# Second attention of a four-layer block: four stack buffers, distances issued one tile sooner, two layer norms in one factor

## The diff under test

The four stacks get a buffer each, and all four are built in the even period. A period's first distance step goes ahead of the values of tile 4 instead of tile 5, and the later ones follow. The semaphore between logarithm and bound is dropped, with the drain on ScalarE that raised it; the bound now waits for the ring slot that the logarithm releases. The factor 0.25 of the query lengths moves into constants of the key stacks. The two layer norms become one factor, `1 / sqrt(var (1 + eps) + eps^2)`, and GpSimd adds the first one's result to X by a multiply and a subtract for each tile.

```diff
         for m in range(TB):
-            if m == TB - 3:
+            if m == TB - 4:
                 out += aux + ahead[:1]
                 aux = []
-            elif m > TB - 3:
-                out += ahead[m - TB + 3:m - TB + 4]
+            elif m > TB - 4:
+                out += ahead[m - TB + 4:m - TB + 5]
             else:
                 out += aux[:1]
                 aux = aux[1:]
             out += [("values", j, m)]
-        return out + ahead[3:]
+        return out + ahead[4:]
...
-        qs = sb("qs", [P, TB, 2 * KC])
-        ks = sb("ks", [P, TB, 2 * KC])
+        stacks = sb("stacks", [P, len(STACKS), TB, 2 * KC])
...
-        oTT = sb("oTT", [P, DC, QC])
+        oTT = xn[:, 0:TILES, :].rearrange("p (c t) d -> p c (t d)", c=DC)
...
-                def root(n):
-
-                    pool.wait_ge(s_var, n + 1)
-                    pool.tensor_tensor(rstd[:], vpe[:], c["half"][:, 0:TB], ALU.pow).then_inc(s_rstd, 1)
+                def roots(b):
+
+                    pool.wait_ge(s_var, b + 1)
+                    if b:
+                        pool.wait_ge(s_xn, b)
+                    pool.tensor_tensor(both[:], var2[:], c["half"][:, 0:TB], ALU.pow).then_inc(s_both, 1)
+                    pool.tensor_tensor(rstd[:], var1[:], c["half"][:, 0:TB], ALU.pow)
...
 
                     xs = X[:, b * TB:(b + 1) * TB, :]
-                    pool.wait_ge(s_x1, b + 1)
-                    pool.tensor_tensor(xs, xs, xn[:], ALU.add)
+                    pool.drain()
+                    pool.tensor_scalar(grow[:], rstd[:], 1.0, None, ALU.add)
+                    pool.tensor_tensor(drop[:], rstd[:], mv[:, :, 0], ALU.mult)
+                    pool.drain()
+                    pool.wait_ge(s_xn, b + 1)
+                    for t in range(TB):
+                        pool.tensor_scalar(tile(b, t), tile(b, t), grow[:, t:t + 1], drop[:, t:t + 1], ALU.mult, ALU.subtract)
                     pool.drain()
...
                     norm = len2[:, :, heads, side:side + 1]
-                    st = (ks if side else qs)[:].rearrange("p t (h n) -> p t h n", h=2)
+                    st = stacks[:, i].rearrange("p t (h n) -> p t h n", h=2)
                     hi2, lo, at = (DH, 2 * DH, 3 * DH + 2) if side else (2 * DH, DH, 3 * DH)
                     pool.wait_ge(s_len, 2 * n + 2)
-                    if n or e:
-
-                        pool.wait_ge(s_qkT, len(STACKS) * n + i - 1)
+                    if n:
+
+                        pool.wait_ge(s_qkT, len(STACKS) * (n - 1) + i + 1)
...
+                for i, (e, side) in enumerate(STACKS):
+                    for h in range(2):
+                        at = h * KC + 3 * DH + (0 if side else 2)
+                        pool.memset(stacks[:, i, :, at:at + 2], 0.25 if side else 1.0)
                 pool.memset(vg[:, :, :, :, DH:DH + 1], 1.0)
                 pool.drain().then_inc(s_init, 1)
-                root(0)
+                roots(0)
+                for i in range(len(STACKS)):
+                    build(0, i)
...
                 residual(0)
-                root(1)
-                for i in range(len(STACKS)):
-                    build(0, i)
                 for j in range(PERIODS):
                     b, p = divmod(j, TB)
                     n = j // 2 + 1
-                    for i in range(2):
-                        if n < UNITS:
-                            build(n, 2 * (j % 2) + i)
+                    if j % 2 == 0 and n < UNITS:
+                        for i in range(len(STACKS)):
+                            build(n, i)
                     if b + 1 < B:
                         if p == 1:
-                            root(2 * b + 2)
-                        if p == 2:
+                            roots(b + 1)
+                        if p == 3:
                             residual(b + 1)
-                            root(2 * b + 3)
...
-                def moments(b, again):
-
-                    if not again:
-                        dve.wait_ge(s_x[b], 16)
+                def moments(b):
+
+                    dve.wait_ge(s_x[b], 16)
+                    if b:
+                        dve.wait_ge(s_xadd, b)
                     for t in range(TB):
-                        v.bn_stats(stats[:, t, :], xn[:, t, :] if again else tile(b, t))
+                        v.bn_stats(stats[:, t, :], tile(b, t))
                     dve.drain()
                     for t in range(TB):
                         v.bn_aggr(mv[:, t, :], stats[:, t, :])
                     dve.drain()
-                    v.tensor_scalar(vpe[:], mv[:, :, 1], LN_EPS, None, ALU.add).then_inc(s_var, 1)
-
...
+                    v.tensor_scalar(var2[:], mv[:, :, 1], 1.0 + LN_EPS, LN_EPS * LN_EPS, ALU.mult, ALU.add)
+                    v.tensor_scalar(var1[:], mv[:, :, 1], LN_EPS, None, ALU.add)
+                    dve.drain().then_inc(s_var, 1)
+
+                def normalise(b):
+
+                    dve.wait_ge(s_both, b + 1)
+                    if b:
                         dve.wait_ge(s_xnT, 2 * b)
                     for t in range(TB):
-                        v.tensor_scalar(xn[:, t, :], xn[:, t, :] if again else tile(b, t), mv[:, t, 0:1],
-                                        rstd[:, t:t + 1], ALU.subtract, ALU.mult)
-                    dve.drain().then_inc(s_xn if again else s_x1, 1)
+                        last = v.tensor_scalar(xn[:, t, :], tile(b, t), mv[:, t, 0:1], both[:, t:t + 1], ALU.subtract, ALU.mult)
+                    last.then_inc(s_xn, 1)
...
                     v.tensor_reduce(mine.rearrange("p t h a -> p (t h a)"),
-                                    square[:].rearrange("p t h a d -> p (t h a) d"), AX_X, ALU.add)
-                    dve.drain()
-                    v.tensor_scalar(mine[:, :, :, 0], mine[:, :, :, 0], 0.25, None, ALU.mult).then_inc(s_len, 1)
+                                    square[:].rearrange("p t h a d -> p (t h a) d"), AX_X, ALU.add).then_inc(s_len, 1)
...
 
-                    dve.wait_ge(s_log, TB * j + m + 1)
+                    R.wait_free(dve, AT["dist", j, m] + PAIRS - 1 + SLOTS, ())
                     v.tensor_scalar(one(m), one(m), LOG_MIN, None, ALU.max).then_inc(s_bound, 1)
...
                                      scale=SHEP_EPS ** -2).then_inc(R.free[(at + pair) % SLOTS], 1)
-                    act.drain().then_inc(s_log, 1)
 
...
-                            last = pe.transpose(slot(n)[:, t * P:(t + 1) * P], (ks if STACKS[x][1] else qs)[:, t, :], ident[:])
+                            last = pe.transpose(slot(n)[:, t * P:(t + 1) * P], stacks[:, x, t, :], ident[:])
```

More of the change, by code:

```diff
@@ L1544, in attention_b @@
         mv = sb("mv", [P, TB, 2])
-        vpe = sb("vpe", [P, TB])
+        var1 = sb("var1", [P, TB])
+        var2 = sb("var2", [P, TB])
         rstd = sb("rstd", [P, TB])
+        both = sb("both", [P, TB])
+        grow = sb("grow", [P, TB])
+        drop = sb("drop", [P, TB])
         xn = sb("xn", [P, TB, D])
@@ L1570, in attention_b @@
         s_var = sem("b_token_variance")
-        s_rstd = sem("b_token_rstd")
-        s_x1 = sem("b_first_layernorm")
+        s_both = sem("b_both_layernorms_rstd")
         s_xadd = sem("b_x_added_up")
@@ L1581, in attention_b @@
         s_qkT = sem("b_stack_transposed")
-        s_log = sem("b_log_distances")
         s_bound = sem("b_log_distances_bounded")
@@ L1657, in _ @@
                 pool.memset(vg[:], 0.0)
-                pool.memset(qs[:], 0.0)
-                pool.memset(ks[:], 0.0)
+                pool.memset(stacks[:], 0.0)
                 pool.drain()
-                for h in range(2):
-                    pool.memset(qs[:, :, h * KC + 3 * DH + 2:h * KC + 3 * DH + 4], 1.0)
-                    pool.memset(ks[:, :, h * KC + 3 * DH:h * KC + 3 * DH + 2], 1.0)
+                for i, (e, side) in enumerate(STACKS):
+                    for h in range(2):
+                        at = h * KC + 3 * DH + (0 if side else 2)
+                        pool.memset(stacks[:, i, :, at:at + 2], 0.25 if side else 1.0)
                 pool.memset(vg[:, :, :, :, DH:DH + 1], 1.0)
                 pool.drain().then_inc(s_init, 1)
-                root(0)
+                roots(0)
+                for i in range(len(STACKS)):
+                    build(0, i)
                 pool.wait_ge(s_w, WLOADS)
                 residual(0)
-                root(1)
-                for i in range(len(STACKS)):
-                    build(0, i)
                 for j in range(PERIODS):
@@ L1782, in add @@
                     xs = X[:, b * TB + x * TILES:b * TB + (x + 1) * TILES, :]
+                    dve.wait_ge(s_xadd, b + 1)
                     R.wait_ready(dve, at, ())
@@ L1787, in _ @@
                 v.memset(qT[:].bitcast(F32), 0.0)
-                moments(0, 0)
+                moments(0)
                 dve.wait_ge(s_w, WLOADS)
@@ L1794, in _ @@
                 dve.drain().then_inc(s_win, 1)
-                normalise(0, 0)
-                moments(0, 1)
```

(7 more changed lines are left out.)

## What the kernel has to compute

```python
x = x + L0_attn_a(layernorm(x));  x = x + L0_ffn(layernorm(x))
x = x + L0_attn_b(layernorm(x));  x = x + L0_ffn(layernorm(x))

def L0_attn_b(X):                       # X is already layernorm(x); 16 heads of 16, batch 4, 1024 tokens
    Xn = (X - mean(X)) / sqrt(var(X) + 1e-5)
    Q, K, V, G = split(Xn @ W_in.T + b_in)
    sq = |q|^2 + |k|^2 - 2 q.k
    W = (1e-4 + sqrt(max(sq, 0))) ** -2
    A = (W / (1e-4 + sum(W))) @ V
    return X + (G * A) @ W_out.T + b_out
```

## Where the time went without the edit

| what | us |
|---|---|
| median of 3 runs | 4295.13 |
| the profiled execution, its time | 4294.21 |
| the profiled execution, its span | 4292.2 |
| busy over the span: PE, DVE, ACT, POOL | 3583.7, 2565.4, 2235.3, 903.8 |
| ACT logarithm (L1853, x512): mean of one; idle before, in all | 1.022; 176.6 |
| ACT sigmoid (L1895, x256): mean of one | 1.897 |
| DVE square (L1813, x256): mean of one | 2.314 |
| DVE bound (L1756, x256): mean of one; idle before, in all | 1.295; 102.2 |
| POOL first copy into a query stack (L1649, x32): mean of one | 2.315 |

### Profiler output for the unedited kernel

The page is one execution under the profiler, slowest core; times in us unless marked ns, Lnnn a source line. Parts: engine busy times, 40 slices in busy tenths (PEclk is TensorE's granted clock), DMA queues, the critical chain, the costliest instruction groups (busy, mean ns, idle before and its releaser), DMA issues. The chain is left out here.

```text
span 4292.2 us, 55940 instructions
## 1 busy us (share of the span) xinstructions
PE 3583.7 (83%) x21924; PEld 2581.6 (60%) x21924; DVE 2565.4 (60%) x3966; ACT 2235.3 (52%) x2873; POOL 903.8 (21%) x883
## 2 busy tenths in 40 slices
PE   5788888888999999995677767766775899999998
PEld 3444454537888899982223323322332788889998
DVE  4555555545443355545988888888887544335554
ACT  2454545554322234434878878878887432224443
POOL 3322212210012101122422321232120001210112
PEclk7999999999999999996777777877777999999999
DMA  3000000001001024321000000000000100102432
GB/s 113 1 1 1 1 1 1 1 1 60 11 26 39 17 75 121 86 55 58 1 1 1 0 1 1 1 1 1 1 0 1 59 11 28 37 17 87 111 85 54
DMA packets 86807, 124.93 MB, mean 29 GB/s; under 512 B 7767, under 2 KB 73257, under 8 KB 86544
## 3 DMA queue, kind: packets, MB, share of 16 engines
q1 hardware_dynamic: 68880, 100.18, 6.8%
q0 software_dynamic: 17664, 21.17, 2.9%
HBM read 85.15 MB, written 42.55 MB: 30 GB/s over the span
## 5 line engine op out<-in xcount | busy, mean ns | idle before, releaser
L1813 DVE TENSOR_TENSOR b_w<-b_w 128x2048 f32<-128x2048 f32 x256 | 584.6, 2314 | 35.9 <-ACT b_w L1895 27.8
L487 DVE TENSOR_REDUCE a_mxp<-a_deep 128x1 f32<-128x512 f32 (+3 forms) x768 | 392.0, 552 | 348.5 <-PE a_deep L667 289.5
L1853 ACT ACTIVATE b_w<-b_ring 128x1024 f32<-128x1024 f32 x512 | 496.4, 1022 | 176.6 <-PE b_ring L1937 145.2
L1925 PE MATMUL b_acc<-b_w,b_vg 128*32 128x512 f32 x2048 | 332.9, 735 | 180.5 <-DVE b_w L1813 180.1
L1895 ACT ACTIVATE b_w<-b_w 128x2048 f32<-128x2048 f32 x256 | 468.0, 1897 | 1.4
L1367 ACT ACTIVATE f1hid<-f1ring 128x512 f32<-128x512 f32 (+2 forms) x256 | 132.3, 517 | 577.5 <-PE f1ring L1447 560.4
L1367 ACT ACTIVATE f2hid<-f2ring 128x512 f32<-128x512 f32 (+2 forms) x256 | 132.4, 517 | 576.7 <-PE f2ring L1447 559.4
L586 ACT ACTIVATE a_prob<-a_wide 128x1024 f32<-128x1024 f32 (+1 forms) x320 | 294.1, 943 | 236.1 <-PE a_wide L697 162.3
L1285 DVE TENSOR_TENSOR f1hid<-f1hid,f1ring 128x512 f32<-128x512 f32 (+2 forms) x256 | 150.1, 587 | 440.4 <-ACT f1hid L1367 440.3
L1285 DVE TENSOR_TENSOR f2hid<-f2hid,f2ring 128x512 f32<-128x512 f32 (+2 forms) x256 | 150.1, 586 | 439.6 <-ACT f2hid L1367 439.5
L1937 PE MATMUL b_ring<-b_qT,b_kT 64*128 64x512 f32 x1024 | 281.7, 581 | 139.8 <-ACT b_w L1853 118.9
(11 more groups left out here) (348 smaller groups left out, 6811.3 us busy)
## 6 DMA issues: line engine op xcount, KB each, us to landing
X<-expert_in SPq DMA_DIRECT2D x16, 650.0 KB, 5.0
expert_in<-a_zeros SPq DMA_DIRECT2D x8, 650.0 KB, 9.7
X<-in_x SPq DMA_DIRECT2D x4, 1024.0 KB, 10.2
x_mid<-X SPq DMA_DIRECT2D x8, 512.0 KB, 3.2
f1raw_x<-in_rd SPq DMA_DIRECT2D x4, 1024.0 KB
f1raw_xf<-in_rg SPq DMA_DIRECT2D x4, 1024.0 KB, 4.9
f1raw_xf<-in_ru SPq DMA_DIRECT2D x4, 1024.0 KB, 7.0
f1raw_g<-in_rg SPq DMA_DIRECT2D x4, 1024.0 KB, 4.8
```

What stands on the lines that cost most here:

```text
L487: v.tensor_reduce(mxp[:, t, 2 * e + h, i:i + 1], dslot(step, h)[:, 0:n], AX_X, ALU.max).then_inc(s_dve, 1)
L1813: v.tensor_tensor(one(m), one(m), one(m), ALU.mult).then_inc(s_wts, 1)
L1853: s.activation(w[:, m, 2 * pair:2 * pair + 2, :].rearrange("p h n -> p (h n)"), slot(at + pair), ACT.Ln, scale=SHEP_EPS ** -2).then_inc(R. ...
L1925: last = pe.matmul(acc[32 * h:32 * h + 32, qc, :], vg[:, u % 2, h, x, :], w[:, x, h, :], start=(x == 0), stop=(x == TB - 1))
```

## A guess before measuring

No engine full; each period ends on a ScalarE-VectorE handover. Odd 5 to 6 us plus even 2, about 7.5 x 16 = 120, plus 12 at the start, less 15, leaves 115 to 120: 4,178 us, range 4,140 to 4,225.

## Measured

Change in run time: -3.1%.

The changed kernel takes 4164.41 us (median of 4 runs, 4154.66 to 4170.94) against 4295.38 us: a ratio of 0.9692, 95% interval 0.9667 to 0.9717. The profiled execution took 4157.98 us, its span is 4156.2 us. These are lines of the page after, span, busy times and groups as before.

A forecast was written before the change was run, and what follows sets the result against it.

The forecast's parts named there:

- Odd periods: Second attention, odd periods: four buffers remove VectorE's 2.21 us stall, sooner distances about 2.29 us; gain 5 to 6 us each.
- the fuller engine: Odd period: once logarithms start about 5 us earlier, VectorE, with eight squares, four operands and eight bounds, is fuller.
- Even periods: Second attention, even periods, ScalarE sets the end: without the drain a tile takes 1.84 us, gaining 2.1 us a period.
- Layer norms inside the batches: Odd periods: moments and normalisation of three batches now lie on VectorE's full path, costing about 15 us.
- Ahead of the first period: Before the first period: the second normalisation, its 6.47 us wait for GpSimd and its moments go, about 12 us.
- The risk that was named: GpSimd's third and fourth stacks 8 us late in every odd period: odd gain gone, time about 4,310 us.
- the sum of 115 to 120 us: Whole kernel: total gain left from the period gains and the start, after the norms' loss, 115 to 120 us.

## Looking back

### Why the prediction came out right in its time, and which steps of it missed

The main cause: the change took four separate waits or pieces of work off the path between ScalarE and VectorE in the second attention, and no single one carries it. The kernel went from 4295.38 to 4164.41 us. With one part put back at a time it lost, by the ratios, 49 us (two layer norms one after the other, 4211.57 us), 33 us (two stack buffers, 4195.8 us), 33 us (the drain behind the logarithms, 4194.39 us) and 14 us (distances where they were, 4171.24 us) of the 132 us that the ratio 0.9692 stands for. That adds up to 129 us (by the medians to 115 of 131 us). It is no proof that the parts are independent: the drain taken alone from the kernel before brought 46 us, not 33, and the distances' 14 us are a gain in odd periods less a loss in even ones.

- **Odd periods: 5 to 6 us each was forecast.** Plain odd periods went from 41.48 to 35.98 us, 5.5 us. The forecast put it down to a VectorE stall of 2.2 us and to distances that sat behind one square too many, about 3 us. With the buffers alone put back the plain odd period is 2.1 us longer, with the distances alone 2.3 us, with the drain alone 1.6 us. Two things in that step were off: the drain, which was not in it, has a share, and VectorE, forecast as the fuller engine, does not end the plain odd period. Its squares pace the first half of the logarithms through TensorE (ScalarE waits 0.95 and 1.72 us). Then ScalarE's last eight run on by themselves for 7.44 us; VectorE's last bound waits 0.57 us for them and the next first square 0.73 us for a sigmoid.
- **Even periods: 2.1 us each was forecast, for logarithms that follow each other at 0.92 us.** The size is right for the drain by itself: taken alone from the kernel before it brought 2.1 us in the plain even period (38.43 to 36.34 us), with 14.78 us for sixteen logarithms, 0.92 us each. The Trainium skill (ScalarE: Activation LUTs, What ACT_TABLE_LOAD costs) says that activations back to back overlap by about 93 ns; the trace agrees, with 1.022 us for one before the change and 0.92 us from one to the next. In the changed kernel only 1.1 us is left. This is a step that failed: the prediction let the sooner distances gain in odd periods and counted nothing for them in even ones. There they put a distance that waits for a logarithm ahead of values that are ready; TensorE stood 2.68 us, VectorE 3.29 us. With the distances sooner in the odd periods only, the plain even period took 36.08 us, the odd one 35.95 us, and the kernel 4149.1 us: the even periods had given back 14 us. Part of that goes with TensorE's granted clock (last section), and these runs do not separate clock and order.
- **Layer norms inside the batches: a loss of 15 us was forecast, and they gained about 15.** This step failed in its sign. It looked at moments and normalisation in odd periods. These had been there before and cost little more now: the odd periods with them gained 4.1 and 4.9 us, where plain ones gained 5.5, so they fell short by 6 us over three batches. It left out the even period that loses its normalisation and its second moments: 45.80 to 37.66 us, 8.1 us in each of three batches, where plain even periods gained 1.1, so 21 us more. With the two norms put back these periods took 49.10 us.
- **Ahead of the first period: 12 us was forecast, for the second normalisation, its moments and its wait for GpSimd; 16.8 came** (first square at 2012.7 and 1995.9 us). The normalisation that feeds the period starts 13.3 us sooner, close to the forecast. The rest lies behind it and was not in the term; 1.5 us of it are the first sixteen logarithms (16.30 us before, 14.77 after, without drains).
- **The risk that was named, GpSimd's third and fourth stack 8 us late in every odd period, did not come about.** In one even period of the changed kernel GpSimd began the four at 2539.28 us of the span and ended at 2560.06; VectorE came to the third at 2569.71 us and did not wait. In the whole run it stood 6.0 us at operands, all of it ahead of the first period, against 41.4 us before.

So the sum of 115 to 120 us fell short of the 132 us measured. The even period was counted 1 us too high, about 16 us over 16 periods; the norms inside the batches were about 30 us too low and the start 5 us. The errors partly cancelled, and that the time came out so near is in part luck.

What stays open: whether the lengths' factor, moved into a constant, is worth anything by itself was not tried. Four executions of the changed kernel spread over 16 us, so the two differences of 14 us rest on the lengths of the periods, from one profiled execution each, more than on the times.

### What to carry to other kernels

An in-order list with a small ring has a best place for each early issue, and it differs between phases that look alike: where the consumer lags (here ScalarE's logarithms in the even periods), an early producer blocks work that is ready. Undo a bundle one part at a time, and split a part by phase when its undoing costs less than the trace promised. When work is fused away, price the periods that lose it, not only those that keep it.

### What the runs showed of the hardware that was not expected

GpSimd's copies stretch by the VectorE instructions that they meet. In the timeline of the changed kernel, GpSimd, the first two copies of an even period, both of 128x256 (the second starts when two squares and two bounds are over), and the last instruction of the fourth stack:

```profile
2539.28 6.86 POOL L1658 CAST b_stacks<-b_qk 128x256 fp32r<-128x256 f32 x1 [42.01 <-DVE b_len L1747]
2546.09 0.40 POOL L1659 CAST b_stacks<-b_qk 128x256 fp32r<-128x256 f32 x1
...
2559.63 0.43 POOL L1663 TENSOR_TENSOR b_stacks<-b_len,b_stacks 128x16 f32<-128x16 f32 x1
```

One copy took 6.86 us, the next 0.40, while VectorE's squares stayed at 2.29 us. The Trainium skill (SBUF — State Buffer, SBUF: two separate sides) says that the port pair which the two engines share is an exclusive lock, taken on VectorE's side by some instructions only, those with two SBUF inputs among them as the squares are, and that the loser blocks fully. The trace agrees with these 6.86 us; no run moved the VectorE instructions away. Later in the same period, against bounds alone, four of GpSimd's operations in a row took 1.10 to 1.51 us each. Here the delay cost nothing: the fourth stack was done at 2560.06 us, and TensorE began to transpose it at 2568.36.

TensorE's granted clock differs between even periods of the same work. These are windows of the changed kernel and of the one with the distances put back, each over the first half of an even period's logarithms (busy time of each engine, then the granted clock, DMA share, GB/s):

```profile
2540.30:2549.20 8.90, 7.86 (x36) 2.00 (x38) 5.61 (x5) 7.03 (x8) 8.38 (x9) 0.62 0.01 2
```

```profile
2242.00:2251.00 9.00, 6.33 (x36) 1.99 (x34) 8.59 (x7) 9.00 (x10) 8.86 (x4) 1.00 0.00 0
```

In the first stretch, 0.62 between the two levels of 1.2 and 2.4 GHz, behind TensorE's wait of 2.68 us, eight matmuls of the values took 1.94 us; in the second, at 1.00, 1.07 us. Plain even periods of the changed kernel took 36.83 to 38.17 us; with the distances put back they took 36.07 to 36.09 us. The longest is the one shown. In the other two the clock of the same stretch was 0.81, and they took 36.83 and 36.90 us, with VectorE waiting 1.82 and 1.89 us for the last values instead of 3.29. So 0.8 us of the loss came at the higher clock, and 1.3 us more where the clock was 0.62. Whether the lower clock follows from TensorE's wait was not tried.
